# Cross-attention and a two-of-eight expert block: from all experts in three-term fp32r to expert lists in DRAM and plain fp32

**Trace summary.** How to read it: one execution, slowest core, us unless ns; L and a number is a source line. 1 busy time by engine, 2 the same in 40 slices (tenths; PEclk the granted TensorE clock), 3 DMA queues, 4 the chain that set the end, 5 groups by cost and what they waited for, 6 DMA issues and landing times.

```text
span 479.5 us, 7261 instructions
## 1 busy us (share of the span) xinstructions
PE 419.5 (87%) x1997; PEld 322.1 (67%) x1997; DVE 398.5 (83%) x860; ACT 295.3 (62%) x499; POOL 246.1 (51%) x205
## 2 busy tenths in 40 slices
PE   6918569997999889997999889997999899979995
PEld 5706358785787668785777668785777568757773
DVE  3694856899879987999879986999879987796895
ACT  3644456657656766657657766757656756656562
POOL 1047446345755385445754385445664395645651
PEclk9966979999999999999999999999999999999999
DMA  6751361032412240031312240032312240004000
GB/s 192 238 122 23 67 179 58 23 65 48 156 44 45 60 177 25 23 66 50 148 44 44 60 177 23 23 71 69 123 44 44 60 177 22 1 0 177 24 0 23
DMA packets 37134, 36.15 MB, mean 75 GB/s; under 512 B 4448, under 2 KB 32944, under 8 KB 36080
## 3 DMA queue, kind: packets, MB, share of 16 engines
q1 hardware_dynamic: 37104, 35.84, 26.2%
HBM read 24.41 MB, written 3.01 MB: 57 GB/s over the span
## 4 chain that ended last, share of the span: by engine, by line
DVE 42%; PE 22%; issue 15%; POOL 15%; SPq 2%; DMA 2%; DVEq 1%; ACT 1%; POOLq 0%; ACTq 0%
DVE h_lo L865 13%; POOL ffn_tmp L810 10%; DVE ffn_tmp L1051 9%; DVE s_max L954 3%; POOL probs L835 2%; SPq L328 2%; DVE r_sum L1066 2%; PE y_ps L368 2%; PE up_ps L368 2%; PE up_ps L369 2%; DVE bs_lo L865 2%; PE up_ps L370 2%; DVE bn L850 2%; PE gate_ps L368 1%; PE gate_ps L369 1%
## 5 line engine op out<-in xcount | busy, mean ns | idle before, releaser
L810 POOL TENSOR_TENSOR ffn_tmp<-ffn_tmp,wb 128x512 f32<-128x512 f32 x128 | 173.8, 1361 | 160.9 <-ACT ffn_tmp L689 153.9
L678 ACT CAST h_hi<-ffn_tmp 128x512 fp32r<-128x512 f32 x128 | 79.1, 618 | 79.3 <-DVE ffn_tmp L1051 79.3
L865 DVE TENSOR_TENSOR h_lo<-ffn_tmp,h_hi 128x512 fp32r<-128x512 f32 x128 | 126.1, 985 | 0.6 <-ACT h_hi L678 0.5
L689 ACT ACTIVATE ffn_tmp<-gate_ps,bgu 128x512 f32<-128x512 f32 x128 | 88.0, 688 | 41.0 <-PE gate_ps L370 38.1
L1051 DVE SCALAR_TENSOR_TENSOR ffn_tmp<-up_ps,bgu,ffn_tmp 128x512 f32<-128x512 f32 x128 | 95.6, 747 | 18.4 <-POOL ffn_tmp L810 13.2
L368 PE MATMUL up_ps<-xn2T_hi,wu_hi 128*128 128x512 f32 x128 | 53.8, 421 | 15.4 <-DVE ffn_tmp L1051 15.3
L368 PE MATMUL y_ps<-h_hi,wo_hi 128*128 128x512 f32 x128 | 55.1, 430 | 2.8 <-DVE h_lo L865 2.7
L368 PE MATMUL gate_ps<-xn2T_hi,wg_hi 128*128 128x512 f32 x128 | 56.9, 444 | 0.0
L369 PE MATMUL gate_ps<-xn2T_lo,wg_hi 128*128 128x512 f32 x128 | 51.0, 399 | 0.0
L369 PE MATMUL up_ps<-xn2T_lo,wu_hi 128*128 128x512 f32 x128 | 50.9, 398 | 0.0
L370 PE MATMUL gate_ps<-xn2T_hi,wg_lo 128*128 128x512 f32 x128 | 50.9, 398 | 0.0
(11 more groups left out here) (206 smaller groups left out, 817.3 us busy)
## 6 DMA issues: line engine op xcount, KB each, us to landing
wb<-expert_weights_scratch SPq DMA_DIRECT2D x8, 1024.0 KB, 4.7
wb<-expert_weights_scratch SPq DMA_DIRECT2D x8, 768.0 KB, 5.5
b_hi<-bs_hi SPq DMA_DIRECT2D x64, 64.0 KB, 2.1
b_lo<-bs_lo SPq DMA_DIRECT2D x64, 64.0 KB, 2.1
x_raw<-in_x_dram SPq DMA_DIRECT2D x9, 256.0 KB, 2.7
wb<-expert_weights_scratch SPq DMA_DIRECT2D x8, 256.0 KB, 3.7
out_dram<-y_out SPq DMA_DIRECT2D x8, 256.0 KB, 2.3
wb<-in_L_ffn_W_gate_dram SPq DMA_DIRECT2D x1, 1024.0 KB, 6.1
```

Of the source, the lines that this page charges most:

```text
L678: copy(h_hi[:, d % NHB, :], h_sb(d)).then_inc(S["h_hi_done"], 1)
L689: nc.scalar.activation(gate_sb(c), gate_ps[c % 2][:, :], ACT.Silu, bias=bgu[:, 0, c:c + 1]).then_inc(S["gate_done"], 1)
L810: nc.gpsimd.tensor_tensor(gw_sb(c), gate_sb(c), wb[:, c // MC, :], ALU.mult).then_inc(S["gw_done"], 1)
L865: return V.tensor_tensor(lo, full, as_f32(hi), ALU.subtract)
```

**Old kernel.**

| | before |
|---|---|
| time, median of three runs | 476.78 us |
| span of the profiled execution | 479.5 us |
| PE busy | 419.5 us (87%) |
| DVE busy | 398.5 us (83%) |
| ACT busy | 295.3 us (62%) |
| POOL busy | 246.1 us (51%) |
| mean granted TensorE clock | 0.970 |
| DMA, q1, share of 16 engines | 26.2% |

**Task.**

```python
def xattn(x, context):
    q, k, v = heads(x @ Wq), heads(context @ Wk), heads(context @ Wv)
    attn = softmax(einsum('bihd,bjhd->bhij', q, k) * 64 ** -0.5)
    return merge(einsum('bhij,bjhd->bihd', attn, v)) @ Wout + bout

def ffn(r):
    probs = softmax(r @ W_router)
    p, idx = top_k(probs, 2)
    p = p / (sum(p) + 1e-8)
    w = einsum('bsk,bske->bse', p, one_hot(idx, 8))
    gate = silu(einsum('bsd,edm->ebsm', r, W_gate) + b_gate)
    up = einsum('bsd,edm->ebsm', r, W_up) + b_up
    out = einsum('ebsm,emd->ebsd', gate * up, W_out) + b_out
    return einsum('bse,ebsd->bsd', w, out)

x = x + xattn(layernorm(x), ctx)
x = x + ffn(layernorm(x))
```

**Patch.** Attention and experts become two stages, one after the other. Attention works on groups of 128 tokens (32 in all), token-major, with plain fp32 operands, so the high and low parts and the expert weights' broadcast are gone. The layer norm's mean is taken out of the weights, and its scale enters the exponent. The normed row of each token, with the number of the place its result goes to as a 129th element, is written to two expert lists in DRAM by indirect DMAs from GpSimd, 8 for each tile; the places come from running counts, made with small matmuls. After all tiles, a table of 72 blocks of 128 rows is computed, with the expert and first row of each. The blocks are worked off in 36 pairs: rows are loaded, transposed, multiplied by that expert's gate and up weights (512 columns of plain fp32), silu and product, transposed, multiplied by the output weights, and scattered by two indirect DMAs to a list by token. A last pass loads both results of every token, weights them, adds them to the residual and stores the tile. The gate and up biases enter the product through the row's last element, which is set to 1 after the norm (a centred row needs only 127 of its 128).

Attention on TensorE and VectorE:

```diff
+            def scores(g):
+                t, k = divmod(g, KT)
...
+                wait(pe, "s_sub", g - 1)
+                mm(S_ps[g % 2][:, :], xT[:, t % 2, k * P:(k + 1) * P],
+                   a_sb[:, t // 2 % 2, t % 2 * BT + k // 2, :, :].rearrange("p h j -> p (h j)"),
+                   start=True, stop=True).then_inc(S["s_ready"], 1)
...
+            def attn(g):
...
+                pe.wait_ge(S["pT_done"], g + 1)
+                for q in range(HP):
+                    last = mm(O_ps[:, k * D:(k + 1) * D], pT[:, g % 2, q, :], b_sb[:, t % 2, k // 2, q, :],
+                              start=False, stop=(k == KT - 1 and q == HP - 1))
+                last.then_inc(S["attn_done"], 1)
...
+            for g in range(G + 3 * KT):
+                t, k = divmod(g, KT)
+                if 1 <= g <= G:
+                    probs_T(g - 1)
+                if k == 0 and t + 1 < NT:
+                    x_T(t + 1)
+                if k == 1:
+                    for n in AB_OF.get(t, ()):
+                        ab_piece(n)
+                if 1 <= g <= G:
+                    attn(g - 1)
+                if k == 3 and 1 <= t <= NT:
+                    x2_T(t - 1)
+                if g + 1 < G:
+                    scores(g + 1)
+                if k == 1 and 2 <= t <= NT + 1:
+                    rank(t - 2)
+                if k == 3 and 1 <= t <= NT:
+                    router(t - 1)
...
+            def sums(g):
+                dve.wait_ge(S["exp_done"], g + 1)
+                V.tensor_reduce(r_sum[:, g % 2, :], probs[:, g % 3, :, :], AX_X, ALU.add).then_inc(S["sums_done"], 1)
+                dve.wait_ge(S["sums_done"], g + 1)
+                wait(dve, "norm_done", g - 1)
+                V.reciprocal(r_inv[:, g % 2, :], r_sum[:, g % 2, :]).then_inc(S["inv_done"], 1)
```

GpSimd in the attention stage, and the scatters to the lists:

```diff
+            def scatter(t, ks):
+                for k in ks:
+                    for n in range(2):
+                        gp.indirect_dma_start(lists, bass.IndirectOffsetOnAxis(ap=slot[:, t % 2, k, n:n + 1].bitcast(U32), axis=0),
+                                              xn2[n][:, t % 2, k, :], None).then_inc(S[f"lists_saved{t % 2}"], 16)
...
+            for g in range(G + 3 * KT):
+                t, k = divmod(g, KT)
...
+                if g < G:
+                    norm(g)
...
+                if k == 2 and 2 <= t <= NT + 1:
+                    pool.wait_ge(S["slot_ready"], t - 1)
+                    pool.wait_ge(S[f"xn2_copied{t % 2}"], ((t - 2) // 2 + 1) * 16)
+                    scatter(t - 2, (0, 1))
+                if k == 3 and 2 <= t <= NT + 1:
+                    scatter(t - 2, (2, 3))
```

The blocks and the last pass (SyncE, TensorE, VectorE, GpSimd):

```diff
+            for j in range(PAIRS):
...
+                for i in range(2):
+                    at = sp.value_load(row_at[0:1, 2 * j + i:2 * j + i + 1], min_val=0, max_val=E * LIST)
+                    sp.dma_start(xr[:, j % NXR, i, :], lists[bass.ds(at, P), :]).then_inc(xr_sem[j % NXR], 16)
...
+            def gate_up(j):
+                for i in range(2):
+                    expert[2 * j + i] = pe.value_load(exp_at[0:1, 2 * j + i:2 * j + i + 1], min_val=0, max_val=E - 1)
+                pe.wait_ge(S["xrT_done"], j + 1)
+                wait(pe, "h_done", j - 1)
+                for i in range(2):
+                    last = mm(gu_ps[j % 2][i][:, :], xrT[:, j % 2, i * P:(i + 1) * P],
+                              wgu[:, bass.ds(expert[2 * j + i], 1), :].rearrange("p a m -> p (a m)"), start=True, stop=True)
+                last.then_inc(S["gu_ready"], 1)
...
+            for s in range(PAIRS + 3):
+                if s < PAIRS:
+                    rows_T(s)
+                if 0 <= s - 2 < PAIRS:
+                    hidden_T(s - 2)
+                if 0 <= s - 1 < PAIRS:
+                    gate_up(s - 1)
+                if 0 <= s - 3 < PAIRS:
+                    down(s - 3)
...
+            def hidden(j):
+                dve.wait_ge(S["silu_done"], j + 1)
+                wait(dve, "hT_ready", j - 1)
+                for i in range(2):
+                    last = V.tensor_tensor(h_sb[:, j % 2, i, :], gu_ps[j % 2][i][:, M:2 * M], g_act[:, j % 2, i, :], ALU.mult)
+                last.then_inc(S["h_done"], 1)
...
+            for t in range(NT):
+                dve.wait_ge(S[f"y_loaded{t % 3}"], (t // 3 + 1) * 16)
+                for k in range(KT):
+                    last = V.scalar_tensor_tensor(x_all[:, t, k, :], y_in[:, t % 3, k, 0, :], w_all[:, t, k, 0:1], x_all[:, t, k, :],
+                                                  ALU.mult, ALU.add)
...
+            for j in range(PAIRS):
+                pool.wait_ge(S["y_done"], 2 * j + 2)
+                for i in range(2):
+                    gp.indirect_dma_start(results, bass.IndirectOffsetOnAxis(ap=xr[:, j % NXR, i, D:ROW].bitcast(U32), axis=0),
+                                          y_sb[:, j % 3, i, :], None, bounds_check=2 * NTOK - 1, oob_is_err=False
+                                          ).then_inc(S[f"y_saved{j % 3}"], 16)
```

More of the change, by code:

```diff
@@ L8 @@
 U32 = mybir.dt.uint32
+I32 = mybir.dt.int32
 ALU = mybir.AluOpType
@@ L189, in wait @@
+        AB_AT = {piece: n for n, piece in enumerate(AB)}
         def wait(eng, name, value):
-            if not isinstance(value, int) or value > 0:
+            if value > 0:
                 eng.wait_ge(S[name], value)
[L194 to L234, removed]
@@ L262, in ot_bank @@
-        def ot_bank(tile, b):
-            return up_ps[0] if first(tile) and b == 1 else O_ps
         block = stack.enter_context(nc.Block())
@@ new lines, in _ @@
+            for t in range(NT + 1):
+                if t == 3:
+                    sp.wait_ge(S["wgu_centred"], E)
+                    sp.dma_start(wgu[D - 1:D, :, 0:M], bg.rearrange("(a e) m -> a e m", a=1)).then_inc(S["bias_loaded"], 16)
+                    sp.dma_start(wgu[D - 1:D, :, M:2 * M], bu.rearrange("(a e) m -> a e m", a=1)).then_inc(S["bias_loaded"], 16)
+                if t + 1 < NT:
+                    move_b(t + 1)
+                if t >= 1:
+                    copy_rows(t - 1)
@@ L390, in _ @@
+            last.then_inc(S["wk_T"], 1)
+            pe.wait_ge(S["ctx_loaded"], 16)
+            for n in range(2):
+                for s in range(4):
+                    last = tr(A_ps[n][0:CD, s * P:(s + 1) * P], ctx_raw[:, 4 * n + s, :], ident[:, :])
+                last.then_inc(S[f"ctx_T{n}"], 1)
+            pe.wait_ge(S["wqT_done"], 1)
+            pe.wait_ge(S["wkT_done"], 1)
             for par in range(2):
@@ new lines, in x2_T, with router @@
+            def x2_T(t):
+                pe.wait_ge(S["xn2_done"], t + 1)
+                wait(pe, "xT_done", min(t + 3, NT))
+                for k in range(KT):
+                    last = tr(X_ps[:, k * P:(k + 1) * P], xn2[0][:, t % 2, k, 0:D], ident[:, :])
+                last.then_inc(S["x2T_ready"], 1)
+            def router(t):
+                pe.wait_ge(S["x2T_done"], t + 1)
+                wait(pe, "pos_done", t)
+                if t == 0:
+                    pe.wait_ge(S["wr_ready"], 1)
+                    pe.wait_ge(S["wvT_done"], 1)
+                for k in range(KT):
+                    last = mm(R_ps[:, k * E:(k + 1) * E], x2T[:, k * P:(k + 1) * P], wr_c[:, :], start=True, stop=True)
+                last.then_inc(S["lg_ready"], 1)
@@ new lines, in rank @@
+            def rank(t):
+                if t == 0:
+                    pe.wait_ge(S["base_ready"], 1)
+                    pe.wait_ge(S["tri_ready"], 1)
+                    pe.wait_ge(S["sel_zero"], 1)
+                wait(pe, "carry_done", t)
+                pe.wait_ge(S["sel_ready"], t + 1)
+                o = R_ps[:, 64:64 + (KT + 1) * E].rearrange("p (k e) -> p k e", e=E)
+                now = sel[:, t % 2, :, :]
+                mm(o, ones[0:1, :], base_row[:, :], start=True, stop=False)
+                mm(o, ones[:, :], now[:, KT:KT + 1, :].to_broadcast([P, KT + 1, E]), start=False, stop=False)
+                for k in range(KT):
+                    mm(o[:, k + 1:KT + 1, :], ones[:, :], now[:, k:k + 1, :].to_broadcast([P, KT - k, E]), start=False, stop=False)
+                mm(o[:, 0:KT, :], tri[:, :], now[:, 0:KT, :], start=False, stop=True).then_inc(S["rank_ready"], 1)
@@ new lines, in _, with rows_T @@
+            pe.wait_ge(S["bias_loaded"], 32)
+            pe.wait_ge(S["wo_loaded"], 16)
+            pe.wait_ge(S["table_ready"], 2)
+            expert = {}
+            def rows_T(j):
+                pe.wait_ge(xr_sem[j % NXR], (j // NXR + 1) * 32)
+                wait(pe, "xrT_done", j)
+                for i in range(2):
+                    last = tr(X_ps[:, i * P:(i + 1) * P], xr[:, j % NXR, i, 0:D], ident[:, :])
+                last.then_inc(S["xrT_ready"], 1)
+            def gate_up(j):
[7 more added lines that the diff above has]
+                last.then_inc(S["gu_ready"], 1)
@@ new lines, in hidden_T, with down @@
+            def hidden_T(j):
+                pe.wait_ge(S["h_done"], j + 1)
```

(192 more changed lines are left out.)

1195 lines of the change are left out of this document (419 added, 776 removed).

**Predicted.** It took the kernel before as bound by TensorE, closely followed by VectorE; after the change, preparation, attention, tail, blocks, last pass and unpriced work add up to about 451 us, said as 455, range 410 to 540 us.

**Effect.** Slower: a run takes 5.8% more time than it did.

| | before | after |
|---|---|---|
| time, median | 475.94 us (6 runs) | 505.33 us (501.07 to 516.07, 6 runs) |
| span of the profiled execution | 479.5 us | 499.0 us |
| PE / DVE / ACT / POOL busy | 87 / 83 / 62 / 51% | 64 / 40 / 29 / 40% |
| mean granted TensorE clock | 0.970 | 0.854 |

The change made the kernel slower: the ratio of the times is 1.058, 95% interval 1.0514 to 1.0646, where 455 us had been forecast. Disturbed runs are left out of the ratios, not of the medians, so a median can lie a little above its ratio.

A forecast was written before the change was run, and what follows sets the result against it.

The forecast's parts named there:

- faster: Whole kernel: the change makes it faster by over 2%, chance 0.56; within 2% had 0.13, slower 0.31.
- what no row priced: Last pass: 15 us added for indirect DMAs on GpSimd between the norms of 1.13 us.
- About 21 us per attention tile, 168 us: Attention: VectorE's 2.2 us per group, some 10 us more per tile, and exponent waits; 168 us for eight tiles.
- The clock as the way to slower: Attention and blocks: TensorE gaps drop the clock; at half clock about 230 and 235 us, near 560 us; slower 0.31.
- slow indirect DMAs push the same way: Whole kernel: slow indirect DMAs also make it slower, as the dropped clock does; no size of their own given.
- 5 us for a pair of blocks: Blocks: a loop closed by TensorE's order takes 5 us a pair, 36 times, 180 us.
- hops and register loads: Blocks: the part of each pair's 5 us for hops between engines and register loads, some 1.1 us.
- The tail at 25 us: Between attention and blocks: the last tiles' routing, the table and the first loads take 25 us.
- The last pass at 30 us: End of the kernel: the last pass moves 6 MB, about 30 us by the early transfer rate.
- early transfer rate: Last pass: the rate by which moving 6 MB was put at about 30 us.
- TensorE not the limit in attention: Attention: TensorE needs less than VectorE, eight fp32 matmuls at 0.8 us each, some 15 us per tile.

**Why the prediction was wrong.**

The forecast was 455 us by a sum of stages, "faster" the likeliest; 505 us was measured, inside the range of 410 to 540 but on the other side. **The main cause is that the 64 indirect scatters to the expert lists stand in GpSimd's in-order queue with the attention's normalization.** Each takes about 1 us of GpSimd and the next starts 1.27 us after it, so two of every four groups had their ready normalization held behind four of them. With plain DMAs from SyncE in their place, to fixed list places, the kernel took 456 to 470 us in four runs, against 501 to 516; attention from tile 2 on (tiles counted from 0) lost 33 us, 32 of them in the steps that had held scatters, and the stage after it some 4. With the scatters kept and the normalization alone moved to VectorE it took 477.6 us, level with before.

By stage, forecast against the profiled 499 us:

| stage | forecast | measured |
|---|---|---|
| preparation and attention, to the last residual (242.8) | 25 + 168 | 242.8 |
| last routing, table, first rows (to 274.0) | 25 | 31.2 |
| blocks, to the last scatter's landing (472.9) | 180 + 8 | 198.9 |
| last pass | 30 | 26.1 |
| what no row priced | 15 | |

- **About 21 us per attention tile, 168 us: the step that failed.** The sum took VectorE's operations (some 19 us a tile) and their waits for the exponent as what sets a tile. From tile 2 on a tile took 28.1 us, because the chain ran through GpSimd's queue. The forecast knew that the indirect DMAs stand on GpSimd between the normalizations, but put them, with all else "that no row prices", at 15 us, and did not ask what stood behind them; taking out the 64 to the lists gave back some 37 us in the two stages that hold them. With the scatters off GpSimd a tile took 21.8 us, near the forecast, but that is luck in part: VectorE was busy for 15.7 us of such a tile, and of the chain of work that set its length TensorE held about 10.6 us and VectorE 4.8. The first two tiles took 25.8 us each (23.89 to 75.44) even without scatters; there the chain names copies of the folded values, which SyncE issued only after the loads of tokens and expert weights and the write of the padding rows (24.5 to 50.4 us). That was not tried.
- **The clock as the way to slower: named, and not the cause.** The granted clock was 0.81 to 0.90 in attention. With matmuls added into TensorE's waits it was 1.00 from 120 to 240 us, and the time was 507.6 us; and at a clock of 0.81 and 0.83 the same two steps took 17.9 us with the scatters and 11.1 without. In the steps without scatters the added matmuls took about 1.6 us of TensorE's order a tile and may have used up what the clock gave back, so its worth there stays open, up to an estimate of 10 us over six tiles. The same sentence's "slow indirect DMAs push the same way" was the part that came true.
- **5 us for a pair of blocks: right.** It took about 5.05 us at the full clock: two gate and up products (2.0, forecast 1.6), silu and product (1.5 with the hops between them, forecast 1.8), transposes and a gap of 0.9 in a loop, as forecast, with terms off by up to 0.4 us that cancel. What stood under "hops and register loads" was the dearest waste of the stage: with TensorE taking a fixed expert for each block, so that the results are those of other experts, a pair took 3.91 us and the kernel 469 us. That is 36 us, as much as the scatters, but the forecast had it in its sum, so it isn't why it failed. Of the 11 us by which the stage went over, 4.6 are the first three pairs, 6.3 to 6.8 us each after a stretch at a granted clock of 0.50 (1.2 GHz), and most of the rest is filling and the last scatters.
- **The tail at 25 us: some 6 us short**, a serial chain of small operations at half clock, with 16 scatters queued to its end; without them the stretch from the last normalization to the first transposed rows was some 4 us shorter.
- **The last pass at 30 us: right.** It moved its 6 MB in 26.1 us. The "early transfer rate" of the forecast fits the first 20 us of the kernel before, 246 GB/s, and not the 98 GB/s from 20 to 40 us, by which it would have been over 60 us.
- **TensorE not the limit in attention: right with the scatters**, where TensorE waited for GpSimd. Its order is not free: with the next tile's folded pieces spread over the four groups in place of one, the step with the pieces fell from 9.05 to 4.75 us, though the time, 499.3 us, is not clear of the kernel after. And without the scatters TensorE holds about half of the chain, busy for 17.3 us of a tile where the forecast had 15.

The Trainium skill's GPSIMD Engine Reference, in "When to use GPSIMD", says that a DMA issued there has its descriptors made by two of GpSimd's own cores. The trace fits: every indirect DMA appears as about 1 us of GpSimd's busy time, though which of its cores work then no run here shows.

**What to carry to other kernels.**

An indirect DMA is an instruction of the engine that issues it: price it, and look at what stands behind it in that engine's order, above all if a chain with few groups in flight goes through the same engine. When work is thinned out until all engines are half idle, sum the chain and the queues, not the work: here VectorE's busy time halved and the kernel got slower. Keep register reads, and operand addresses made from them, out of a loop that one engine closes.

**What the runs showed of the hardware.**

- An indirect DMA of 128 rows cost GpSimd 0.96 to 1.02 us, at one per 1.27 us; the plain DMAs of the same rows from SyncE went out 0.47 us apart. The Trainium skill's page DMA: Bandwidth & Descriptors, in "SWDGE vs HWDGE vs iDMA", calls the hardware path, which DMAs from SyncE take, "faster setup but less flexible". That fits: these plain DMAs wrote to fixed places.
- Two register reads ahead of a pair, with the weights' address made from them, cost TensorE's loop about 1.1 us: 0.88 us that the profile doesn't name but lists as "issue", and 0.26 us by which the product is longer (1.99 against 1.73).
- A TensorE kept at the full clock by useless work, while its real work waited for another engine, made the kernel no faster: granted clock 1.00 in place of 0.81 to 0.90 in attention, 507.6 us in place of 505.3.
- A small VectorE operation (128x32 results) took 1.05 us where it began while GpSimd's normalization ran (at 140.56 us), and 0.19 us in the kernel with the normalization on VectorE. Why was not tested.
